# Two cross-attention and feed-forward layers on eight cores: first rows normalised by VectorE, loads and warm-up products placed anew, last outputs in two parts, turns redone

## The chip, the cores and the metric

The kernel runs on the 8 cores of one Trainium2 chip. Each core gets 4 of the 32 sequences and shares nothing with the others; the host only lays out the inputs. The metric is the device time in microseconds of the slowest core.

## What is computed

```python
x = x + xattn0(layernorm(x), ctx)      # 16 heads of 16, 77 context rows per sequence, softmax, Wo, biases
x = x + ffn0(layernorm(x))             # rows to 8 bits by their largest magnitude, weights to -1/0/1 by their mean
                                       # magnitude; 256 -> 1024, depthwise conv of 3 along the sequence, silu, -> 256
x = x + xattn1(layernorm(x), ctx)
x = x + moe1(layernorm(x))             # router: sigmoid, best 2 of 4 groups, best 4 of 16 experts; each expert
                                       # silu(x w1) * (x w3), then w2, weighted; plus one shared expert
```

`x` is (32, 256, 256), `ctx` is (32, 77, 256), all float32.

## The kernel before

A core works on its 1024 rows as two streams of 512 rows, stream 0 and stream 1 (a digit at the end of a tile's name). Each stream has four PSUM banks A to D and its own SBUF tiles. A stream is a list of steps (`front_steps`, `stream_steps`), and every engine runs through the steps of both streams, in an order written out by hand: `TURNS` has for each engine a string of digits, each saying which stream goes on to its next `yield` (`merge`). So an engine's instructions stand in one fixed order; semaphores tie the engines together, and an engine that waits holds up everything behind it, of the other stream too.

The steps at the start, of which the text speaks:

- `ln`: VectorE takes row statistics of `xin` (`tile_stats` L951, `layernorm_stats` L954 to 962: mean and variance, then `neg_mean` and `var_eps`), GpSimd makes `rstd` by a power (L1282) and `shift` (L1284), ScalarE writes the normalised rows `xn` in four tiles (L835).
- `keys` (L530): the context times Wk into bank C, four matmuls; ScalarE reads it into `kT` (L822), GpSimd spreads it over the heads into `kblk` (L1310). `vals` (L541): the context times Wv into bank D, then VectorE adds the bias (`v_keys`, L1092) and SyncE sends it out to DRAM and back as `v_rows`.
- `xT` (L509): eight transposes of `xn` into banks A and B, which ScalarE copies to `xnT` (L766). `q` (L573): two halves of two matmuls, each into a bank of its own.
- `sc` (L592): scores of 6, 6 and 4 heads of a tile of 128 rows, alternately into banks A and B. VectorE takes the maxima (L1103) and subtracts them on the way out (L1109), ScalarE takes exponents (L783) in two parts, one of 924 columns and one of 308, and only when both are done may TensorE transpose the probabilities (`pt`, L605). `av` (L619) multiplies by the values. The bank of a score chunk is free again only after VectorE's subtraction.

`load_ffn` on ScalarE's queue fetches the feed-forward weights (2 MB) right after the first normalisation; `ternary` rounds them, and its four products of column sums (L554, `wsum`) are a mark at about an eighth of the span. Then come the feed-forward steps, the second attention, the router and 17 experts per stream: `h1` and `h3` (L732), `y` (L746) into banks C and D of the stream, and at the end `out`: VectorE adds both banks to `xr` (L1266) and SyncE stores them (L482) in two pairs.

Of the kernel before, what the change touches and what calls it, by code (L numbers as in the profile page):

```python
# [43 lines left out]
LAG = 2  # L44
CHUNK = 2
# [29 lines left out]
def front_steps():  # L75
# [20 lines left out]
    steps = [("ln", 0), ("keys", 0), ("kblk", 0), ("vals", 0), ("xT", 0), ("q", 0)]  # L96
# [21 lines left out]
def stream_steps(g):  # L118
# [5 lines left out]
    for n in range(SPLIT_SLOTS):  # L124
# [9 lines left out]
    "sp": "01010110001111000001010011001001010110100101011110001110011",  # L134
    "pe": "0010100100110011010101101000110010011100000000100100101101100001100100000110100110111011111111101100"
           "1100000000010010100110111111111001011010000011010100000000000001000110010100010001110111101110110011"
           "1101110100110111101100111111111011000010010111010110000001010100101101101001110001110111110101001011"
           "0000101010011001101101001011011100011110011",
    "act": "0000110011101001101001010010010101010001010010101111011101000100001000000100001001111111111111111100"
           "0000000000001011000011001011010111100101111011011101111110100101001100100101000011010010101010110011"  # L140
           "1001011111001101110010000101101001100011111000110011010011000000000010111111111111",
    "dve": "0000111100000001111101000100010100010000101010000000001011100101011001100010011000011101000001011100"
           "0011110001111110001010100010001000001001000010110000010010100011101000101011101111010101010111111111"
           "1111111101000101001010001010000000000000011101101011110111111100101111001111010111101100011110111100"
           "0000000000001111111111111110000001101001110001011101101101100010110100101010110101010110000000000000"
           "00000000000111111111111111111111111",
    "pool": "0101010010000000001000011110001111001000000110101001011001011011101011010010011010110011010110010010"
           "0000000111111011111",
# [49 lines left out]
def build(nc, dram):  # L198
    ctx = ExitStack()
    with ctx:  # L200
# [49 lines left out]
        class Stream:  # L250


            def __init__(self, g):
# [3 lines left out]
                def own_sem(name):  # L257
                    return sem(f"{name}{g}")
# [104 lines left out]
                self.s_ready = own_sem("s_ready")  # L363
                self.sc2_ready, self.q2_ready, self.mhi_ready = own_sem("sc2_ready"), own_sem("q2_ready"), own_sem("mhi_ready")
# [36 lines left out]
        def _(sp):  # L401
# [88 lines left out]
        def _(pe):  # L490
# [25 lines left out]

            def program(st):
                bank, bank_full = st.bank, st.bank_full
                for s in st.steps:
# [43 lines left out]
                    elif what == "q":  # L563
# [4 lines left out]
                        for o, b in enumerate("DC"):  # L568
# [7 lines left out]
                    elif what == "sc":  # L576
# [5 lines left out]
                        if t == 0 and c == 0:  # L582

                            both_read(st, "CD", ("q", l))
# [149 lines left out]
                    elif what == "y":  # L734
# [19 lines left out]
        def _(act):  # L754
# [53 lines left out]
            def program(st):  # L808
                bank = st.bank
                for s in st.steps:  # L810
# [14 lines left out]
                    elif what in ("ln", "lnf", "mln"):  # L825
# [3 lines left out]
                        src = st.xin if s == ("ln", 0) else st.xr  # L829
                        if s == ("ln", 0):  # L830
                            for half in range(2):
                                act.wait_ge(st.x_in[half], 16)
# [577 lines left out]
```

## Time and profile before

| | us |
|---|---|
| runs, median of 3 | 369.3 (366.97 to 385.07) |
| the profiled execution, its own time | 367.16 |
| its span on the slowest core | 364.7 |
| spans of its 8 cores | 361.7 to 364.7 |
| busy on the core of the page: TensorE, VectorE, ScalarE, GpSimd | 330.1, 233.9, 178.2, 168.4 |

The profile page is of the slowest core, and its span runs from the first to the last instruction of that core; the execution's own time is 2.5 us longer. TensorE is busy for nine tenths of it, and the question in each stretch is whether it is busy or waits for another engine.

### The profile page before, as it was taken

The numbers are of one execution on the slowest core, as the hardware profiler recorded it, in microseconds if no ns is written. First come the engines' busy times: TensorE is split into PE (matmuls) and PEld (weight loads), VectorE is DVE, ScalarE is ACT, GpSimd is POOL, SyncE is SP. The second block draws the span as 40 slices with busy tenths as digits, with TensorE's granted clock in tenths as the row PEclk, the third lists the DMA queues.
The fourth block names the chain that finished last, engine by engine and source line by source line (L and its number), as shares of the span: only waits on it lengthen the run. The fifth ranks groups of instructions, "written<-read, shape, count | busy, mean of one in ns | idle before, by whom it ended". The sixth has DMA issues, their size and how long they took to land.

```text
span 364.3 us, 5288 instructions; the slowest of 8 cores (361.7 to 364.7 us)
## 1 busy us (share of the span) xinstructions
PE 330.1 (91%) x1924; PEld 270.5 (74%) x1924; DVE 233.9 (64%) x493; ACT 178.2 (49%) x304; POOL 168.4 (46%) x130
## 2 busy tenths in 40 slices
PE   0999999999676868989999989999999999999995
PEld 0756889977465553676889857898888988898885
DVE  1438988677989989887767675344444634555323
ACT  1465346256875414465675562545444444435440
POOL 0197179312221128069000112497556767666781
PEclk9999999999989696999999999999999999999998
DMA  7996100000464000000011503442836155571003
GB/s 138 274 163 140 29 3 0 2 0 2 44 146 140 2 0 1 2 1 3 0 45 43 175 0 120 88 177 53 253 114 235 55 164 153 183 227 69 2 0 115
DMA packets 33444, 30.58 MB, mean 84 GB/s; under 512 B 22354, under 2 KB 25452, under 8 KB 33420
## 3 DMA queue, kind: packets, MB, share of 16 engines
q1 hardware_dynamic: 31620, 27.32, 27.2%
q10 hardware_dynamic: 1800, 2.94, 3.0%
q8 instruction: 15, 0.25, 0.3%
q14 instruction: 9, 0.07, 0.1%
HBM read 28.51 MB, written 1.74 MB: 83 GB/s over the span
## 4 chain that ended last, share of the span: by engine, by line
PE 72%; DVE 17%; ACT 5%; DMA 2%; issue 2%; POOL 1%; DVEq 0%; ACTq 0%; POOLq 0%
PE bank_A L732 13%; PE bank_B L732 12%; PE bank_D L619 8%; PE bank_D L746 7%; PE bank_C L746 7%; PE bank_C L605 4%; PE bank_A L592 4%; PE bank_B L592 4%; PE bank_B L645 2%; DVE arena L974 2%; DMA att_w<-in_att_w 2%; DVE am_block L981 2%; PE bank_D L573 2%; PE bank_C L573 1%; DVE arena L1201 1%
## 5 line engine op out<-in xcount | busy, mean ns | idle before, releaser
L1236 DVE TENSOR_TENSOR w_lo<-raw_w,w_hi 128x768 fp32r<-128x768 f32 x34 | 46.6, 1384 | 45.3 <-ACT w_hi L896 45.3
L1354 POOL TENSOR_TENSOR u_lo<-arena,u_hi 128x512 fp32r<-128x512 f32 x34 | 45.5, 1344 | 29.7 <-ACT u_hi L925 29.5
L1348 POOL TENSOR_TENSOR arena<-arena 128x512 f32<-128x512 f32 x32 | 47.4, 1488 | 22.9 <-ACT arena L916 22.9
L1282 POOL TENSOR_TENSOR rstd<-var_eps,neg_half 128x4 f32<-128x4 f32 x8 | 8.1, 1014 | 94.4 <-DVE var_eps L962 94.4
L925 ACT ACTIVATE u_hi<-arena 128x512 fp32r<-128x512 f32 x34 | 21.2, 629 | 57.8 <-DVE arena L1260 55.6
L766 ACT ACTIVATE arena<-bank_C 128x512 f32<-128x512 f32 (+2 forms) x50 | 25.7, 526 | 45.2 <-PE bank_C L605 40.8
L1260 DVE TENSOR_TENSOR arena<-arena,bank_B 128x512 f32<-128x512 f32 x34 | 22.9, 683 | 33.4 <-POOL arena L1348 21.6
L619 PEld LDWEIGHTS bank_D<-vals,arena 128*128 128x128 f32 (+1 forms) x320 | 38.9, 192 | 2.6 <-DVE arena L1120 1.5
L619 PE MATMUL bank_D<-vals,arena 128*128 128x51 f32 (+3 forms) x320 | 39.2, 269 | 1.2 <-DVE arena L1120 1.2
L896 ACT ACTIVATE w_hi<-raw_w 128x768 fp32r<-128x768 f32 x34 | 28.2, 838 | 5.2 <-PE bank_D L746 5.1
L732 PE MATMUL bank_A<-xmT_hi,w_hi 128*128 128x512 f32 x68 | 27.1, 399 | 0.3 <-ACT arena L916 0.3
L732 PE MATMUL bank_A<-xmT_hi,w_lo 128*128 128x512 f32 x68 | 26.7, 393 | 0.0
L732 PE MATMUL bank_B<-xmT_hi,w_hi 128*128 128x512 f32 x68 | 26.6, 391 | 0.0
L732 PE MATMUL bank_B<-xmT_hi,w_lo 128*128 128x512 f32 x68 | 26.6, 391 | 0.0
L732 PE MATMUL bank_A<-xmT_lo,w_hi 128*128 128x512 f32 x68 | 26.5, 389 | 0.0
L732 PE MATMUL bank_B<-xmT_lo,w_hi 128*128 128x512 f32 x68 | 26.5, 389 | 0.0
L605 PEld LDWEIGHTS bank_C<-ident,arena 128*128 128x128 f32 (+1 forms) x160 | 19.2, 140 | 9.4 <-issue 2.2
L916 ACT ACTIVATE arena<-bank_A 128x512 f32<-128x512 f32 x34 | 19.7, 591 | 12.6 <-PE bank_A L732 12.3
L605 PE MATMUL bank_C<-ident,arena 128*128 128x128 f32 (+1 forms) x160 | 24.5, 275 | 0.3 <-ACT arena L783 0.2
L783 ACT ACTIVATE arena<-arena 128x924 f32<-128x924 f32 (+1 forms) x32 | 21.8, 712 | 4.4 <-DVE arena L1109 4.4
L1339 POOL TENSOR_TENSOR arena<-arena 128x510 f32<-128x510 f32 x8 | 10.3, 1292 | 29.1 <-DVE arena L974 29.1
L592 PE MATMUL bank_A<-arena 128*128 128x308 f32 (+2 forms) x64 | 21.4, 439 | 1.2 <-ACT arena L766 1.0
(172 smaller groups left out, 830.5 us busy)
## 6 DMA issues: line engine op xcount, KB each, us to landing
raw_w<-in_moe_w SPq DMA_DIRECT2D x34, 384.0 KB, 4.7
arena<-comb_rows SPq DMA_DIRECT2D x16, 512.0 KB, 6.2
raw_w<-in_ff_w ACTq DMA_DIRECT2D x4, 512.0 KB, 6.9
att_w<-in_att_w SPq DMA_DIRECT2D x6, 256.0 KB, 4.4
xin<-in_x SPq DMA_DIRECT2D x4, 256.0 KB, 7.2
out<-xr SPq DMA_DIRECT2D x4, 256.0 KB, 2.3
v_rows_scratch<-v_keys SPq DMA_DIRECT2D x4, 154.0 KB
v_rows<-v_rows_scratch SPq DMA_DIRECT2D x8, 72.0 KB, 3.1
```

The source lines that it names most:

```text
L592: mm = nc.tensor.matmul(bank[b][:, (lo - h0) * CTX:(hi - h0) * CTX], st.qT[:, o, t * P:(t + 1) * P], st.kblk[:, seq, o, lo - 8 * o:hi - 8 ...
L605: mm = nc.tensor.transpose(bank["C"][0:n, j * P:(j + 1) * P], st.prob[:, t % 2, r:r + n], ident[:])
L619: mm = nc.tensor.matmul(bank["D"][:, lo * VW:(hi + 1) * VW], st.probT[0:n, i, :], st.vals[0:n, t // (T // NB), c, 0:hi - lo + 1, :].rearra ...
L732: mm = nc.tensor.matmul(bank[b][:], w[:, k, :], x[:, k, :], start=j == 0, stop=j == 3 * KD - 1)
L746: mm = nc.tensor.matmul(st.yb[t // 2][:, t % 2 * D:(t % 2 + 1) * D], u[:, n % 2, t * P:(t + 1) * P], st.w2(w, n), start=n == 0 and j == 0 ...
L766: return nc.scalar.activation(out, src, func, **kw).then_inc(st.bank_free[b], 1)
L783: nc.scalar.activation(part, part, ACT.Exp, scale=HD ** -0.5).then_inc(st.p_ready, 1)
L896: nc.scalar.activation(st.w_hi[:, n % SPLIT_SLOTS, :], st.raw[:, n % RAW_SLOTS, :], ACT.Copy).then_inc(st.hi_ready, 1)
L1236: nc.vector.tensor_tensor(st.w_lo[:, n % SPLIT_SLOTS, :], st.raw[:, n % RAW_SLOTS, :], st.w_hi[:, n % SPLIT_SLOTS, :].bitcast(F32), ALU.su ...
L1260: nc.vector.tensor_tensor(st.m_t[:, n % 2, :], st.m_silu[:, n % 2, :], bank["B"][:], ALU.mult).then_inc(bank_free["B"], 1)
L1348: nc.gpsimd.tensor_tensor(st.m_silu[:, n % 2, :], st.m_silu[:, n % 2, :], st.comb_b[:, c % 2, j, :], ALU.mult).then_inc(st.u_ready, 1)
L1354: nc.gpsimd.tensor_tensor(st.u_lo[:, n % 2, :], st.m_t[:, n % 2, :], st.u_hi[:, n % 2, :].bitcast(F32), ALU.subtract).then_inc(st.ulo_read ...
```

## The change

- The first normalisation (`ln` of layer 0) is done by VectorE: four subtract-and-multiply operations of 128x256 per stream with mean and `rstd`. `neg_mean`, `shift` and ScalarE's four operations are gone there; the other three normalisations are as before.
- TensorE multiplies a tile of ones by itself 28 times (128x128 each, into bank B of stream 1, which nobody reads) before its first step.
- The step list begins `keys`, `ln`, `kblk`, `xT`, `vals`, `q`, where it was `ln`, `keys`, `kblk`, `vals`, `xT`, `q`.
- `rowmask` is issued three places earlier on SyncE's queue; `load_ffn` comes after ScalarE's copies of the first transposes.
- `q` fills C first, then D; the first score chunk waits for the reading of C alone, the second for that of D.
- GpSimd may change stream between the two sequences of `kblk`.
- Of the last outputs, the first pair waits for a new semaphore that TensorE raises when half of the last `y` is done.
- All five strings of `TURNS` are new.

```diff
+WARMUP = 28
-    steps = [("ln", 0), ("keys", 0), ("kblk", 0), ("vals", 0), ("xT", 0), ("q", 0)]
+    steps = [("keys", 0), ("ln", 0), ("kblk", 0), ("xT", 0), ("vals", 0), ("q", 0)]
...
-    "sp": "01010110001111000001010011001001010110100101011110001110011",
+    "sp": "01010111000101100001100001101001011010101100101101101100011",
...
             sp.dma_start(headmask[:], dram["headmask"]).then_inc(headmask_in, 16)
+            sp.dma_start(rowmask[:], dram["rowmask"]).then_inc(rowmask_in, 16)
             for st in streams[1:]:
...
-            sp.dma_start(rowmask[:], dram["rowmask"]).then_inc(rowmask_in, 16)
...
+            pe.wait_ge(dve_setup, 1)
+            for _ in range(WARMUP):
+                nc.tensor.matmul(streams[-1].bank["B"][:, 0:P], ones[:], ones[:], start=True, stop=True)
...
-                        for o, b in enumerate("DC"):
+                        for o, b in enumerate("CD"):
...
-                        if t == 0 and c == 0:
-
-                            both_read(st, "CD", ("q", l))
+                        if t == 0 and c < 2:
+
+                            both_read(st, "CD"[c], ("q", l))
...
+                            if n == NE - 1 and t == 1:
+                                mm.then_inc(st.y_first, 1)
...
-                    elif what in ("ln", "lnf", "mln"):
+                    elif what in ("ln", "lnf", "mln") and s != ("ln", 0):
...
-                        if s == ("ln", 0) and st is streams[0]:
-                            load_ffn()
...
+                        if s[1] == 0 and st is streams[0]:
+                            load_ffn()
...
+                        if s == ("ln", 0):
+                            yield
+                            dve.wait_ge(st.rstd_ready, 1)
+                            for t in range(T):
+                                nc.vector.tensor_scalar(st.xn[:, t, :], st.xin[:, t, :], st.mv[:, t, 0:1], st.rstd[:, t:t + 1],
+                                                        ALU.subtract, ALU.mult).then_inc(st.xn_ready, 1)
...
-                        yield
-                        dve.wait_ge(st.y_done, NE)
                         for pair in range(2):
+                            yield
+                            if pair == 0:
+                                dve.wait_ge(st.y_first, 1)
+                            else:
+                                dve.wait_ge(st.y_done, NE)
...
                         for b in range(NB):
+                            if b:
+                                yield
```

TensorE at the start of the program, before. `ctxT` is the context, `att_w` the attention weights, `xn` the normalised rows, `arena` holds the transposed rows, queries and keys:

```order
L530 MATMUL bank_C0<-ctxT0,att_w 128x154 x4
L541 MATMUL bank_D0<-att_w,ctxT0 77x256 x4
L530 MATMUL bank_C1<-ctxT1,att_w 128x154 x4
L509 MATMUL bank_A0<-ident,xn0 128x128
...
L541 MATMUL bank_D1<-att_w,ctxT1 77x256 x4
L573 MATMUL bank_D0<-arena0,att_w 128x512 x2
L573 MATMUL bank_C0<-arena0,att_w 128x512 x2
L509 MATMUL bank_A1<-ident,xn1 128x128
...
L592 MATMUL bank_A0<-arena0 128x462
L592 MATMUL bank_B0<-arena0 128x154
L592 MATMUL bank_B0<-arena0 128x308
L573 MATMUL bank_D1<-arena1,att_w 128x512 x2
```

The same place now:

```order
L521 MATMUL bank_B1<-ones 128x128 x28
L536 MATMUL bank_C0<-ctxT0,att_w 128x154 x4
L511 MATMUL bank_A0<-ident,xn0 128x128
...
L547 MATMUL bank_D0<-att_w,ctxT0 77x256 x4
L536 MATMUL bank_C1<-ctxT1,att_w 128x154 x4
L579 MATMUL bank_C0<-arena0,att_w 128x512 x2
L579 MATMUL bank_D0<-arena0,att_w 128x512 x2
L598 MATMUL bank_A0<-arena0 128x462
L511 MATMUL bank_A1<-ident,xn1 128x128
...
L547 MATMUL bank_D1<-att_w,ctxT1 77x256 x4
L579 MATMUL bank_C1<-arena1,att_w 128x512 x2
...
L598 MATMUL bank_A1<-arena1 128x462
```

The first transposes moved ahead of the first values, the first score chunk of stream 0 ahead of the transposes of stream 1, and the second chunk of stream 0 behind all queries and the first chunk of stream 1.

VectorE at the first scores, before (`mx` the maxima, `arena` the probabilities):

```order
L1103 TENSOR_REDUCE mx0<-bank_A0 128x6
L1109 TENSOR_TENSOR arena0<-bank_A0,mx0 128x462
L1103 TENSOR_REDUCE mx0<-bank_B0 128x6
L1109 TENSOR_TENSOR arena0<-bank_B0,mx0 128x462
L1103 TENSOR_REDUCE mx0<-bank_A0 128x4
L1109 TENSOR_TENSOR arena0<-bank_A0,mx0 128x308
L1103 TENSOR_REDUCE mx0<-bank_B0 128x6
L1103 TENSOR_REDUCE mx1<-bank_A1 128x6
```

And now:

```order
L1114 TENSOR_REDUCE mx1<-bank_A1 128x6
L1120 TENSOR_TENSOR arena1<-bank_A1,mx1 128x462
L1120 TENSOR_TENSOR arena0<-bank_A0,mx0 128x462
L1114 TENSOR_REDUCE mx0<-bank_B0 128x6
L1114 TENSOR_REDUCE mx1<-bank_B1 128x6
L1120 TENSOR_TENSOR arena1<-bank_B1,mx1 128x462
L1120 TENSOR_TENSOR arena0<-bank_B0,mx0 128x462
L1114 TENSOR_REDUCE mx0<-bank_A0 128x4
L1114 TENSOR_REDUCE mx1<-bank_A1 128x4
L1120 TENSOR_TENSOR arena1<-bank_A1,mx1 128x308
L1120 TENSOR_TENSOR arena0<-bank_A0,mx0 128x308
```

The maxima of stream 0's first chunk stand ahead of these rows, but its subtraction now stands behind both operations of stream 1's first chunk, and the two streams alternate from there.

At the end TensorE's last groups were, before, `h1` and `h3` of stream 1's last expert, two `y` of stream 0, and two `y` of stream 1; now one of stream 0's `y` stands between that `h1` and that `h3`.

## Rows read from the trace of the kernel before

**Rows 1.** Cores: span and mean granted TensorE clock of three of the eight.

```profile
core 1: 361.7 us, clock 0.995
...
core 3: 364.3 us, clock 0.974
core 4: 364.7 us, clock 0.980
```

**Rows 2.** Windows of core 4: busy time of PE, PEld, DVE, ACT, POOL, then granted clock.

```profile
35.00:70.00 35.00, 35.00 (x255) 31.17 (x256) 29.25 (x59) 16.20 (x31) 19.01 (x10) 1.00 0.02 4
...
135.00:160.00 25.00, 22.56 (x107) 14.04 (x106) 20.66 (x44) 11.33 (x20) 10.09 (x11) 0.80 0.01 1
...
220.00:340.00 120.00, 120.00 (x684) 104.73 (x683) 57.23 (x79) 54.03 (x87) 76.35 (x55) 1.00 0.47 144
```

**Rows 3.** Chain of work that ended last, core 4: start, length, what.

```profile
11.29 3.70 PE bank_D L541 x8
...
17.22 1.73 PE bank_D L541 x8
18.95 1.72 PE bank_D L573 x4
...
24.21 0.78 PE bank_B L592 x4
...
71.62 1.05 PE bank_C L530 x8
...
83.03 0.11 PE bank_A L509
...
139.27 3.75 PE bank_D L573 x4
```

**Rows 4.** Timeline of core 4, first 26 us: start, length, engine, line, tiles.

```profile
7.24 2.39 PE L530 MATMUL bank_C<-ctxT,att_w 128*128 128x154 f32 x8 [7.24 <-DMA att_w<-in_att_w]
...
8.27 0.16 DVE L962 TENSOR_SCALAR var_eps<-mv 128x4 f32<-128x4 f32 x1
8.59 1.01 POOL L1282 TENSOR_TENSOR rstd<-var_eps,neg_half 128x4 f32<-128x4 f32 x1 [8.15 <-DVE var_eps L962]
...
24.25 0.64 DVE L1103 TENSOR_REDUCE mx<-bank_A 128x6 f32<-128x462 f32 x1 [4.44 <-PE bank_A L592]
...
24.92 0.64 DVE L1109 TENSOR_TENSOR arena<-bank_A,mx 128x462 f32<-128x462 f32 x1
25.48 0.63 DVE L1103 TENSOR_REDUCE mx<-bank_B 128x6 f32<-128x462 f32 x1
```

**Rows 5.** Timeline of VectorE, core 4, at the quantising of stream 1.

```profile
93.67 1.14 DVE L1156 TENSOR_SCALAR xn<-xn,inv 128x256 f32<-128x256 f32 x4
```

**Rows 6.** Groups by line and form: the second exponent; count, busy, mean ns, idle before.

```profile
L783 ACT ACTIVATE arena<-arena 128x308 f32<-128x308 f32 x16 | 7.2, 455 | 2.6 <-DVE arena L1109 2.6
```

**Rows 7.** Timeline of VectorE, core 3, the end of the first statistics.

```profile
10.76 0.17 DVE L962 TENSOR_SCALAR var_eps<-mv 128x4 f32<-128x4 f32 x1
```

**Rows 8.** Timelines of TensorE: first `pt` and `wsum` of core 4, `wsum` of core 3.

```profile
31.11 0.60 PE L605 MATMUL bank_C<-ident,arena 128*128 128x128 f32 x4
...
45.74 0.51 PE L554 MATMUL bank_A<-wsum,ones 128*128 128x2 f32 x4
...
45.58 0.51 PE L554 MATMUL bank_A<-wsum,ones 128*128 128x2 f32 x4
```

**Rows 9.** Windows of core 4 before and in its spell at the lower clock.

```profile
132.00:134.00 2.00, 0.00 (x0) 0.00 (x0) 2.00 (x15) 0.00 (x0) 0.00 (x0) 1.00 0.00 0
...
136.00:138.00 2.00, 1.82 (x8) 1.16 (x8) 2.00 (x4) 1.51 (x4) 2.00 (x3) 0.50 0.01 4
```

**Rows 10.** Timeline of core 4 at the end: the last `u_lo` and the last additions.

```profile
357.25 1.29 POOL L1354 TENSOR_TENSOR u_lo<-arena,u_hi 128x512 fp32r<-128x512 f32 x1 [1.46 <-ACT u_hi L925]
...
360.48 0.69 DVE L1266 TENSOR_TENSOR xr<-bank_C,xr 128x512 f32<-128x512 f32 x1 [1.59 <-PE bank_D L746]
361.09 0.68 DVE L1266 TENSOR_TENSOR xr<-bank_D,xr 128x512 f32<-128x512 f32 x1
```

More of the change, by code:

```diff
@@ L147 @@
[L147 to L148 removed]
+    "sp": "01010111000101100001100001101001011010101100101101101100011",
+    "pe": "0001000111110101100011100000010011011010000000001100010101010111011000010001010011111001111111101100"
+           "1010000001000010101011101111111010110010000011001100000000000001000011100010101000101001101111111001"
+           "1111101101011011110110011111111011000010010101111010010001000110011101011001011100111101101010010001"
+           "0110001011100110101011101101100010010101011",
@@ new lines @@
+    "act": "0000101111100011001000101000101001011010001010111101110100010000000101000010100111111011111111100000"
+           "0000000010101100001100110001000111111111101011111011111010010100011110000010110100001101011011011001"
+           "1010111011100001010101000110101001110101111001010001101010010000000111110111100111",
+    "dve": "0000011110111001100110001001010010000010001010000010100100001010110010111000100011100010100000001111"
+           "0000111100011110100101110100001000001010000100001110000001000010111001001010111101111110101000111111"
+           "1111111101110001010011001000100000000000011001101101010001111011111111101101111110011101000111101111"
+           "0000000000000011111111111111100001000111001110010111011010010011000110011110110010010110100101000000"
+           "00111001111000111101100101110100111",
@@ L149 @@
+    "pool": "0011010100010000000010000111100001101110100010010101010011101010110110101001010010011010110111100001"
+           "0101011000111010101",
 }
@@ L824, in program @@
                         a.then_inc(st.bank_free["C"], 1)
-                    elif what in ("ln", "lnf", "mln"):
+                    elif what in ("ln", "lnf", "mln") and s != ("ln", 0):
                         yield
                         ln = LN_INDEX[s]
[L829 to L832, printed above, removed]
-                        act.wait_ge(st.rstd_ready, 2 * (ln + 1))
+                        act.wait_ge(st.rstd_ready, 2 * ln + 1)
                         for t in range(T):
-                            nc.scalar.activation(st.xn[:, t, :], src[:, t, :], ACT.Identity, bias=st.shift[:, t:t + 1],
+                            nc.scalar.activation(st.xn[:, t, :], st.xr[:, t, :], ACT.Identity, bias=st.shift[:, t:t + 1],
                                                  scale=st.rstd[:, t:t + 1]).then_inc(st.xn_ready, 1)
-                        if s == ("ln", 0) and st is streams[0]:
-                            load_ffn()
                     elif what == "oT":
@@ L848, in program @@
                             read_out(st, b, s, st.xnT[:, k, :], bank[b][:])
+                        if s[1] == 0 and st is streams[0]:
+                            load_ffn()
                     elif what == "q":
                         yield
-                        for o, b in enumerate("DC"):
+                        for o, b in enumerate("CD"):
                             if o:
@@ L951, in tile_stats, with layernorm_stats @@
                     st.links.mark(nc.vector.bn_stats(st.stats[:, t, :], src[:, t, :]))
-            def layernorm_stats(st):
+            def layernorm_stats(st, first):
                 st.links.wait()
@@ L959, in layernorm_stats @@
                 st.links.wait()
-                nc.vector.tensor_scalar(st.neg_mean[:], st.mv[:, :, 0], -1.0, None, ALU.mult).then_inc(st.var_ready, 1)
+                if not first:
+                    nc.vector.tensor_scalar(st.neg_mean[:], st.mv[:, :, 0], -1.0, None, ALU.mult).then_inc(st.var_ready, 1)
                 nc.vector.tensor_scalar(st.var_eps[:], st.mv[:, :, 1], EPS, None, ALU.add).then_inc(st.var_ready, 1)
@@ L1076, in program @@
                             yield
-                        yield from layernorm_stats(st)
+                        yield from layernorm_stats(st, s == ("ln", 0))
+                        if s == ("ln", 0):
[4 more added lines that the diff above has]
+                                                        ALU.subtract, ALU.mult).then_inc(st.xn_ready, 1)
                     elif what == "vals":
@@ L1280, in program @@
                         ln = LN_INDEX[s]
-                        pool.wait_ge(st.var_ready, 2 * (ln + 1))
+                        pool.wait_ge(st.var_ready, 2 * ln + 1)
                         nc.gpsimd.tensor_tensor(st.rstd[:], st.var_eps[:], neg_half[:], ALU.pow).then_inc(st.rstd_ready, 1)
-                        pool.wait_ge(st.rstd_ready, 2 * ln + 1)
-                        nc.gpsimd.tensor_tensor(st.shift[:], st.neg_mean[:], st.rstd[:], ALU.mult).then_inc(st.rstd_ready, 1)
+                        if ln:
+                            pool.wait_ge(st.rstd_ready, 2 * ln)
+                            nc.gpsimd.tensor_tensor(st.shift[:], st.neg_mean[:], st.rstd[:], ALU.mult).then_inc(st.rstd_ready, 1)
                     elif what == "ternary" and s[1] > FF_PIECES:
```

13 lines of the change are left out of this document (1 added, 12 removed).

## The prediction

> **What bounds the kernel now.** Read the cores first. They end within 3 us of each other and the slowest is core 4, with core 3 half a microsecond behind; both have a mean clock some two hundredths below core 1 [rows 1]. Then the windows. From 35 to 70 us TensorE is busy all of the time, and from 220 to 340 us again, with VectorE, ScalarE and GpSimd well below it: there the sum of the matmuls is the time, and a saving made earlier is passed on whole. From 135 to 160 it is not full and ran at a granted clock of 0.80 [rows 2]. Then the chain at the start: on core 4 it is the first `vals`, 3.70 us for eight matmul records where the same eight take 1.73 later, in the same stream of work [rows 3]. So TensorE began at half its rate (1.2 instead of 2.4 GHz), and what stands in front of 11.29 us is only the first `keys` [rows 4]. The change works on two places: the first 32 us and the last 4.
>
> **The warm-up products.** 28 matmuls of 128 columns. At the lower level a `vals` matmul of 256 columns takes 3.70/4 = 0.92, so one of 128 takes 0.46; at the upper level 1.73/8 = 0.22 [rows 3]. All at the lower level they last 12.9 us, all at the upper 6.1. They start at about 1 us, behind VectorE's memset of the ones. On core 4 the level rose about when the 3.70 us row ended; by that row I take 4 us low (8.7 products) and 19.3 at 0.22: 8.2 us, so they end at 9.3. The first `keys` on core 4 could start at 7.24 and now starts 2 us later, but takes 1.05 instead of 2.39 [rows 3, 4] and ends at 10.3 instead of 9.6. Nothing hides this but the next wait, for `xn0`.
>
> **The first normalisation.** `rstd` ends 1.33 us after VectorE starts `var_eps` [rows 4]. Then VectorE needs a start (0.1) and four operations of 128x256; four of that kind of shape, with a column per row as factor, took 1.14 [rows 5]. With 0.3 for the last pair of transposes the first `vals` can start 2.9 us after `var_eps`: at 11.2 on core 4, where the weights for it land at 11.29 anyway, so V = 11.3. On core 3 the rows of x land later, `var_eps` starts at 10.76 [rows 7] and V = 13.7. Before, `vals` did not stand behind `xT` and core 3 used this time. If the new operation costs like a plain copy or twice as much, V moves by 0.5 down or 1.1 up on such a core. VectorE has nothing else to do then. ScalarE is freed of four operations, and its six load issues now stand behind the transposes' copies, ahead of its reading of `q`; TensorE has two `q` halves and a `vals` in hand meanwhile, so I cost them at nothing, at worst 1 us of waiting in front of the first scores. `rowmask`'s earlier issue delays stream 1's rows by less than 1 us, and these have some 2 us to spare behind stream 0's work on VectorE.
>
> **From V to the first `pt`.** Durations at the upper level: `vals` 1.73, `keys` 1.05, a half of `q` 1.72, a full score chunk 0.78, eight transposes 8 x 0.11 [rows 3]. In the new order TensorE has, from V, `vals`, `keys`, two halves of `q`, one chunk, transposes, `vals`, two halves, one chunk of stream 1: 14.0 us. Now VectorE: its maxima of stream 1's first chunk can only start there, and stream 0's subtraction stands behind it. From that point to the subtraction that completes tile 0 are eleven operations, with starts 0.67 apart where one needs the one before it and 0.56 otherwise [rows 4], less for the four of 308 columns (0.4 to 0.5): 5.9 us with the last one's length. Then ScalarE's 0.46 [rows 6] and the handing over: the first `pt` at V + 20.6. TensorE's work from V to there is 18.2 us, so it waits 2.4 us in this stretch, where the old order had none, and another 0.4 before stream 1's first `pt`, whose exponent is queued behind stream 0's copy. On core 4 that is 31.9 against 31.11 before [rows 8], but two score chunks more are done by then (1.3 us). From the old `pt` to `wsum` are 14.6 us [rows 8], of which 0.4 was idle; so now 12.9 + 0.4, and `wsum` stands at V + 33.9: core 4 at 45.2 against 45.74, core 3 at 47.6 against 45.58. The start gains 0.5 on core 4 and loses 2.0 on core 3: what the clock gives is spent on waiting for `xn0` and on the alternating order of VectorE. Bounds: without the 2.8 us of waiting core 4 gains 3.3 and core 3 gains 0.8; with VectorE's starts all at 0.67 both are 0.7 worse.
>
> **The middle.** To 70 us and from 220 on TensorE is full, and the new order has the same products. Between, VectorE's order differs in places of one or two rows; I take zero. Nearest row for a bound: the 2.4 us by which TensorE falls short of the window 135 to 160 [rows 2]; 2 us either way.
>
> **The end.** The pair of bank C no longer waits for the last half of `y`: VectorE's second addition starts where the first did, 361.09 - 360.48 = 0.6 earlier [rows 10]. Against it, the last `h3` of stream 1 is later by one group of `y`; GpSimd's last `u_lo` (1.29) then ends about when TensorE wants it, a wait of 0.1 to 0.3. The end gains 0.5, between 0 and 0.7.
>
> **Sum.** Core 3: 364.3 + 2.0 - 0.5 = 365.8. Core 4: 364.7 - 0.5 - 0.5 = 363.7. The slowest is now a core with late rows of x, at 365.8. The execution's own time was 367.16 for a span of 364.7, 2.5 more: 368.3. That is 1.1 above the profiled execution and 1.0 below the median of the runs shown; a measurement of this kernel tells about 2% (7.4 us) from no change, so this is no change.
>
> **Rivals.** *The start's gain lands.* If VectorE's alternating does not hold TensorE (its starts are closer, or x lands early on every core), the slowest core is core 3 with -0.8 - 0.5, 363.0, and the time 365.5; with x early everywhere 364.7 - 3.3 - 0.5 + 2.5 = 363.4. For it: VectorE is idle 4.44 us ahead of its first maxima [rows 4]. Against it: its order is fixed, and eleven operations are eleven operations.
>
> *The spell at the lower clock in the middle goes.* On core 4 TensorE did nothing from 132 to 134, and from 134 on the granted clock was 0.50, the lower level [rows 9]; two matmuls of `q` took 3.75 instead of 1.72 [rows 3]. A redone order that keeps TensorE busy there saves that 2.0 and some tenths: 368.3 - 2.3 = 366.0. For it: core 1 has a clock of 0.995 and the shortest span [rows 1]. Against it: TensorE waits there for the maxima of both streams, and these rows hardly moved.
>
> *Slower: the upper level is lost before it is used.* Where x lands late (core 3), TensorE does `keys` at once and then has only eight transposes, spread over 2 to 3 us, until V. If the level falls there, as it fell after the idle stretch at 132 to 134 [rows 9], `vals` takes 3.70 again and `keys` 2.39: with part of `q` the lower level costs 2.5 us, and the time is 370.8. It decides where that gap is longer than the gap of 1.7 us that core 4 had between its first `keys` and `vals`. The Trainium skill, in "TensorE: Matmul & The Clock Gate", Part 4 (PE-mode transpose), says that transposes do not count as busy for the clock; by that rule the gap on core 3 would be as good as idle and this rival would come true there. The same page, Part 1, has the idle state as the throttled one, which the half rate of the first rows agrees with.
>
> *The order of the middle costs or gives more than 2 us*: VectorE, full in that window, would show it; 366 or 371.
>
> **Numbers.** Forecast 368.3, own range 366.5 to 369.5: 0.45. The start's gain lands, 363.4 to 365.5: 0.2. The spell goes, 366.0: 0.12. The level is lost, 370.8: 0.13. The middle, 366 or 371: 0.1. The range that holds eight in ten: 363.4 to 371.4. Faster by over 2% needs both gains and a slow median before, 0.05; slower by over 2% needs the lost level and a bad middle together, 0.04; the rest within, 0.91.
>
> **What would show it.** The first `vals` at 11.3 on early cores and 13.5 or more on late ones, in 1.7 us; about 2.4 us of TensorE idle between the first scores and the first `pt`, put down to VectorE's subtractions; `wsum` at V + 33.9; TensorE full to 70 us; VectorE's last two additions in the end a half microsecond apart from `y`'s. The prediction is wrong if TensorE is full between the first scores and the first `pt`, if `vals` takes 3.7 us, or if the windows from 70 to 160 move by more than 2 us.

## The result and the profile after

Three runs of the changed kernel took 374.66, 374.74 and 376.25 us, median 374.7, against 369.3 before. The ratio to before is 1.018, with a 95% interval from 1.014 to 1.023. The change makes the kernel 1.8% slower; the interval leaves open whether it is more or less than 2%. Forecast was 368.3 us, at most 371.4.

The profiled execution is the slowest of the three, 376.25 us. The comparisons leave out executions in which the cores of one die ran at a lower clock; three of the runs below (e9 to e11) had too few others for a ratio and are read by the profile, e10 and e11 by the six cores other than 2 and 3 behind the first `wsum`.

The cores of the kernel after, with span and mean granted clock:

```profile
core 0: 366.9 us, clock 0.975
core 1: 369.5 us, clock 0.976
core 2: 365.8 us, clock 0.981
core 3: 371.2 us, clock 0.972
core 4: 369.5 us, clock 0.972
core 5: 370.0 us, clock 0.971
core 6: 374.5 us, clock 0.967
core 7: 366.9 us, clock 0.981
```

In [rows 1] the spans lie within 3 us and core 1 has a clock of 0.995. Now they lie 9 us apart, and no core has more than 0.981 in any of the three executions. (In the kernel before, between one and six of the eight cores have 0.985 or more, depending on the execution.) So there are two questions: what sets the cores apart, and what took the upper clock level from all of them.

The first is answered at the start. VectorE, GpSimd and TensorE of core 6, from the timeline of each (start, length, engine, line, tiles):

```profile
10.69 0.17 DVE L967 TENSOR_SCALAR var_eps<-mv 128x4 f32<-128x4 f32 x1
12.05 3.29 DVE L1087 TENSOR_SCALAR xn<-xin,mv,rstd 128x256 f32<-128x256 f32 x4 [1.19 <-POOL rstd L1296]
```

```profile
12.43 2.44 POOL L1327 TENSOR_TENSOR arena<-kT,headmask 128x616 f32<-128x616 f32 x2 [0.42 <-ACT kT L830]
```

```profile
12.61 0.30 PE L511 MATMUL bank_A<-ident,xn 128*128 128x128 f32 x1 [1.09 <-DVE xn L1087]
...
13.85 0.33 PE L511 MATMUL bank_A<-ident,xn 128*128 128x128 f32 x1 [0.83 <-DVE xn L1087]
...
15.08 0.33 PE L511 MATMUL bank_A<-ident,xn 128*128 128x128 f32 x1 [0.79 <-DVE xn L1087]
...
15.75 3.50 PE L547 MATMUL bank_D<-att_w,ctxT 128*77 128x256 f32 x8
```

The four normalisations took 3.29 us, and not 1.14 as their nearest row did [rows 5]. GpSimd's two `kblk` operations (1.2 us each) run in the same 3 us. TensorE's transposes follow one by one with waits between, and `vals` starts at 15.75, 5.06 us behind `var_eps` where 2.9 was forecast, and at the lower level. The same on core 0, where x lands early:

```profile
8.25 0.17 DVE L967 TENSOR_SCALAR var_eps<-mv 128x4 f32<-128x4 f32 x1
9.62 1.38 DVE L1087 TENSOR_SCALAR xn<-xin,mv,rstd 128x256 f32<-128x256 f32 x4 [1.20 <-POOL rstd L1296]
...
17.36 4.09 DVE L1087 TENSOR_SCALAR xn<-xin,mv,rstd 128x256 f32<-128x256 f32 x4 [1.13 <-POOL rstd L1296]
```

```profile
10.95 2.43 POOL L1327 TENSOR_TENSOR arena<-kT,headmask 128x616 f32<-128x616 f32 x2 [1.37 <-ACT kT L830]
...
17.64 7.30 POOL L1327 TENSOR_TENSOR arena<-kT,headmask 128x616 f32<-128x616 f32 x6 [0.31 <-ACT kT L830]
```

Stream 0's four are done when `kblk` begins (1.38 us); stream 1's, beside six operations of `kblk`, take 4.09. Over all cores and both streams the four took 1.38, 2.29, 3.2 to 3.3 or 4.09 us, in steps of 0.9. On core 6 one operation, by its own record, took 400 ns at least and 1421 at most; the step is about three quarters of a `kblk` operation.

The second question is answered in the windows. Core 6 (busy time of PE, PEld, DVE, ACT, POOL, then granted clock), to read beside [rows 2], and TensorE's timeline there:

```profile
35.00:70.00 35.00, 33.01 (x222) 26.85 (x222) 31.19 (x63) 17.45 (x31) 21.22 (x13) 1.00 0.21 46
...
135.00:160.00 25.00, 19.27 (x94) 11.68 (x92) 21.03 (x48) 6.57 (x11) 10.88 (x9) 0.79 0.00 1
220.00:340.00 120.00, 118.09 (x668) 101.16 (x669) 59.89 (x109) 55.38 (x89) 74.12 (x53) 1.00 0.46 142
```

```profile
142.93 1.16 PE L664 MATMUL bank_D<-ident,inv 128*128 128x128 f32 x8 [1.71 <-DVE inv L1203]
146.63 0.45 PE L511 MATMUL bank_A<-ident,xn 128*128 128x128 f32 x1 [2.54 <-ACT xn L839]
...
149.72 3.75 PE L579 MATMUL bank_C<-arena,att_w 128*128 128x512 f32 x4 [1.01 <-ACT arena L774]
153.26 3.01 PE L579 MATMUL bank_D<-arena,att_w 128*128 128x512 f32 x4
```

Of the 2.0 us that TensorE lacks from 35 to 70, 1.6 lie before 40, as this core's first `pt` comes only at 40.11; the 1.9 that it lacks from 220 to 340, where the kernel before has none, were not followed up. What matters here lies between.

Here `inv` holds the scales by which stream 1's feed-forward rows are rounded to 8 bits; the step `sbc` (L664) is the four short products that spread them over the partitions. TensorE has three waits in a row (1.71, 2.54 and 1.01 us), with two short groups between them, and then works through `q` of layer 1 at half rate. Before, the waits were 2.6 to 2.9, at most 0.9, and 1.0 to 1.1 us; cores 0, 3, 4 and 7 did `q` at half rate and cores 1, 2, 5 and 6 took 1.96 us for its first half. Now all eight do it at half rate, in whole or in part. The order of VectorE explains the wait of 2.54: stream 0's last row statistics, whose `var_eps` stood just ahead of stream 1's `inv`, now have their `var_eps` 1.4 us behind it. Core 0, before and then after:

```profile
134.35 0.16 DVE L962 TENSOR_SCALAR var_eps<-mv 128x4 f32<-128x4 f32 x1
134.42 0.17 DVE L1192 TENSOR_SCALAR inv<-inv 128x4 f32<-128x4 f32 x1
```

```profile
135.64 0.16 DVE L1203 TENSOR_SCALAR inv<-inv 128x4 f32<-128x4 f32 x1
...
137.03 0.16 DVE L967 TENSOR_SCALAR var_eps<-mv 128x4 f32<-128x4 f32 x1
```

Read by the mark `wsum`, which on core 6 came at 53.18 (45.0 to 47.2 over the cores before, two of them in [rows 8]), each run splits into a start and a rest. "First `wsum`" and "rest" (span less `wsum`) in this table are of the profiled execution, over the cores:

| kernel | ratio to before (95%) | first `wsum` | rest, mean |
|---|---|---|---|
| before | 1 | 45.0 to 47.2 | 316.4 to 319.0, 317.6 |
| after | 1.018 (1.014, 1.023) | 47.3 to 53.2 | 318.4 to 321.3, 319.6 |
| e1 after, old order of the rest | 1.009 (1.005, 1.014) | 47.2 to 52.2 | 316.1 to 317.9, 317.0 |
| e2 before, new order of the rest | 1.012 (1.009, 1.015) | 45.0 to 46.9 | 321.9 to 324.3, 323.0 |
| e3 after, first `kblk` held | 1.013 (1.008, 1.018) | 47.5 to 51.2 | 318.6 to 321.2, 319.7 |
| e4 before, 28 products in front | 0.997 (0.993, 1.000) | 43.7 to 48.5 | 316.4 to 320.2, 318.2 |
| e5 after, one `vals` forward | 1.015 (1.009, 1.021) | 47.2 to 54.4 | 318.3 to 321.4, 319.8 |
| e6 before, products in one wait | 0.999 (0.998, 1.001) | 45.1 to 47.5 | 317.5 to 320.1, 319.0 |
| e7 before, VectorE normalises | 1.003 (1.001, 1.005) | 46.7 to 48.4 | 317.4 to 320.3, 319.1 |
| e8 after, no products in front | 1.016 (1.012, 1.019) | 47.5 to 51.7 | 318.4 to 321.8, 319.8 |
| e9 after, statistics forward | none | 47.0 to 53.4 | 317.6 to 319.2, 318.5 |
| e10 after, `kblk` of both held | none | 44.9 to 47.6 | 319.3 to 321.1, 320.1 |
| e15 before, waits filled (e11 is the same kernel) | 0.988 (0.984, 0.992) | 44.5 to 46.9 | 315.7 to 316.6, 315.9 |
| e12 = e10 with e1 | 0.995 (0.993, 0.998) | 44.7 to 47.4 | 317.0 to 318.9, 318.0 |
| e13 after, waits filled | 1.009 (1.006, 1.013) | 47.5 to 53.1 | 316.1 to 318.2, 317.2 |
| e14 = e12, waits filled | 0.992 (0.988, 0.995) | 44.9 to 47.7 | 316.0 to 317.5, 316.8 |

The mean rest of a kernel moves from one execution to the next with the number of cores at half rate: the kernels that have the old code and orders behind the start have 317.6, 318.2 and 319.1 (before, e4, e7), those with the new 319.6 to 320.1 (after, e3, e8, e10).

### The profile page after: what moved, and what is told of

It is laid out like the page before. It is cut to its first block, busy times and chain, and to the rows that moved or that the text cites. A ratio compares the mean times of both kernels' runs of the same rounds, so it can differ in the third digit from the quotient of the medians.

```text
span 374.5 us, 5394 instructions; the slowest of 8 cores (365.8 to 374.5 us)
## 1 busy us (share of the span) xinstructions
PE 342.7 (92%) x1980; PEld 277.9 (74%) x1980; DVE 238.5 (64%) x499; ACT 175.2 (47%) x296; POOL 169.5 (45%) x128
## 4 chain that ended last, share of the span: by engine, by line
PE 66%; DVE 21%; ACT 5%; POOL 3%; DMA 2%; issue 2%; POOLq 0%; SPq 0%; DVEq 0%
PE bank_A L738 11%; PE bank_B L738 11%; PE bank_D L625 8%; PE bank_C L752 6%; PE bank_D L752 6%; PE bank_C L611 4%; PE bank_A L598 4%; PE bank_B L598 3%; PE bank_B L651 3%; DVE am_block L986 3%; DVE arena L979 2%; DMA xin<-in_x 2%; PE bank_C L579 2%; DVE xn L1087 2%; PE bank_D L547 2%
## 5 line engine op out<-in xcount | busy, mean ns | idle before, releaser
L1247 DVE TENSOR_TENSOR w_lo<-raw_w,w_hi 128x768 fp32r<-128x768 f32 x34 | 44.0, 1300 | 34.0 <-ACT w_hi L900 33.9
L1371 POOL TENSOR_TENSOR u_lo<-arena,u_hi 128x512 fp32r<-128x512 f32 x34 | 48.1, 1420 | 31.1 <-ACT u_hi L929 31.1
L1365 POOL TENSOR_TENSOR arena<-arena 128x512 f32<-128x512 f32 x32 | 45.1, 1419 | 22.2 <-ACT arena L920 17.3
L929 ACT ACTIVATE u_hi<-arena 128x512 fp32r<-128x512 f32 x34 | 21.3, 631 | 54.4 <-DVE arena L1271 48.6
```

The lines of the kernel that those rows point to most:

```text
L1247: nc.vector.tensor_tensor(st.w_lo[:, n % SPLIT_SLOTS, :], st.raw[:, n % RAW_SLOTS, :], st.w_hi[:, n % SPLIT_SLOTS, :].bitcast(F32), ALU.su ...
L1365: nc.gpsimd.tensor_tensor(st.m_silu[:, n % 2, :], st.m_silu[:, n % 2, :], st.comb_b[:, c % 2, j, :], ALU.mult).then_inc(st.u_ready, 1)
L1371: nc.gpsimd.tensor_tensor(st.u_lo[:, n % 2, :], st.m_t[:, n % 2, :], st.u_hi[:, n % 2, :].bitcast(F32), ALU.subtract).then_inc(st.ulo_read ...
```

## The experiments

**Start or rest.** The five orders were cut behind stream 0's first attention: e1 has the kernel after up to there and the old orders behind it, e2 the kernel before with the new orders behind it. The edit is in the strings of turns alone.

> The kernel after, with all five orders as they are up to the end of stream 0's first attention and the old orders behind that. If the loss comes from the start alone (first wsum 2 to 7 us later than before, by core), the first wsum stays at 47 to 53 us and the time at 374 to 375. If 2 to 4 us of it come from the redone order of the middle (windows 100 to 160 us at a clock of 0.52 to 0.76 on all cores now), the spans behind wsum fall back to 316.4 to 318.7 us and the time to 371 to 372.

> The kernel before, start and order included, with the new orders behind the end of stream 0's first attention. If the start alone is to blame, 369 (ratio 1.00). If the order of the middle is to blame for 2 to 4 us, 371 to 373, with two stretches at the lower clock between 120 and 160 us on every core.

e1 takes away about half of the loss, 1.018 to 1.009, and its rest falls by 2.6 us. e2 puts 1.2% on the kernel before without touching its start. So the loss has two halves, and neither is the start alone.

e2's rest, 323.0, is 3.4 above that of the kernel after with the same orders. Only the orders are the same: e2 has the old code of `q` and of the last outputs, so its scores wait until both halves of `q` are read. e2, core 1, and then the kernel after, core 5:

```profile
146.10 1.88 PE L563 MATMUL bank_C<-arena,att_w 128*128 128x512 f32 x4
148.76 1.04 PE L582 MATMUL bank_A<-arena 128*128 128x462 f32 x2 [0.78 <-ACT arena L756]
```

```profile
150.32 1.88 PE L579 MATMUL bank_D<-arena,att_w 128*128 128x512 f32 x4
152.04 0.94 PE L598 MATMUL bank_A<-arena 128*128 128x462 f32 x2
```

That is 2.66 us from the second half of `q` to the scores against 1.72, and the same once more in stream 1. From TensorE's last product to the end of the span e2 takes 4.5 us and the kernel after 3.7. Together this is 2.7 of the 3.4 us; the remaining 0.7 is not explained. e1 has the new code of both, so against it, and not against the kernel before, the new orders are to be priced: 319.6 less 317.0 is 2.6 us.

**`kblk` and the normalisation.** e3 holds only stream 0's first `kblk` behind stream 0's normalisation; e10 holds the others behind stream 1's too:

```diff
                         for b in range(NB):
                             if b:
                                 yield
+                            if s[1] == 0:
+                                pool.wait_ge(streams[0 if st is streams[0] and b == 0 else 1].xn_ready, T)
```

> The kernel after, with GpSimd's first kblk operations waiting until stream 0's four normalisations are done. If kblk stretches them (1.38 us alone, 2.3 to 3.3 beside kblk), they take 1.4 us on every core and the first vals starts at var_eps + 2.9 to 3.0 everywhere, 0.9 to 1.8 us earlier on cores 1 and 3 to 6; the time falls by 1 to 2 us to 373, and by more where the clock level is then kept. If their length has another cause (landing of x, VectorE's own queue), nothing of it changes: 374.7.

> The kernel after, with GpSimd's kblk of both streams behind VectorE's normalisation of both (stream 0's first half behind stream 0's alone). If the two engines exclude each other there, stream 1's four operations take 1.4 instead of 4.1 us, and the first pt comes at V + 20.6 to 21 instead of V + 22.8 on cores at the upper level; the time is 1 to 2 us below that of the run with stream 0's alone held (1.0130), ratio 1.008 to 1.011. If kblk then comes too late for stream 1's scores or GpSimd's vals, the gain is eaten: 1.013.

In e3 stream 0's four operations take 1.38 us on all eight cores and `vals` starts at `var_eps` + 3.1 to 3.4. On the late cores 0, 2 and 5 that is 13.6 to 13.8 us, where the kernel after had 15.75 to 16.55 on its late cores. Stream 1's still take 4.09 and keep TensorE for 3.1 us from its first scores to stream 1's `vals`; on cores 2, 5, 6 and 7 this `vals` then takes 3.0 to 3.6 us instead of 1.89, and the first `pt` comes 24.4 behind V and not 22.8. So the collision in stream 1 can cost the clock level too, and e3's slowest cores are such ones. The ratio falls from 1.018 to 1.013, though the two intervals overlap. In e10 both are free. GpSimd's six operations take 7.15 us for 7.30, though on core 0 they end 1.0 us later. VectorE and then GpSimd of core 0 in e10:

```profile
9.70 1.38 DVE L1087 TENSOR_SCALAR xn<-xin,mv,rstd 128x256 f32<-128x256 f32 x4 [1.19 <-POOL rstd L1296]
...
17.22 1.38 DVE L1087 TENSOR_SCALAR xn<-xin,mv,rstd 128x256 f32<-128x256 f32 x4 [1.13 <-POOL rstd L1296]
```

```profile
18.77 7.15 POOL L1329 TENSOR_TENSOR arena<-kT,headmask 128x616 f32<-128x616 f32 x6 [1.59 <-DVE xn L1087]
```

From V, the start of `vals`, the first `pt` comes after 20.4 us on seven of the cores and `wsum` after 33.45 (21.0 and 34.06 on core 7). Stream 1's `vals` takes 1.89 on all eight. In the kernel after it was 22.8 and 35.9 on core 0. Those 2.4 us are stream 1's normalisation. In the executions that can be compared e10 took 368.97 and 369.12 us; e9, with the collision and on the same chip, took 372.62 to 374.34. The collision is shown: the only edit is that GpSimd waits for VectorE's normalisation. The Trainium skill, in "SBUF — State Buffer", section "Who interferes with whom", says that a `tensor_scalar` of VectorE that uses both of its ports and an operation of GpSimd shut each other out for the whole instruction. The rows agree that an operation that meets one waits for it: an operation of 350 ns becomes one of 1300 beside operations of 1200. That the ports are the reason is the page's; no run here shows it.

**One part alone, one part gone.** e7 is the kernel before with VectorE normalising (`load_ffn` then waits for it), e4 the kernel before with the products in front, e8 the kernel after without them.

```diff
-WARMUP = 28
+WARMUP = 0
...
+                        if s == ("ln", 0):
+                            dve.wait_ge(st.rstd_ready, 1)
+                            for t in range(T):
+                                nc.vector.tensor_scalar(st.xn[:, t, :], st.xin[:, t, :], st.mv[:, t, 0:1], st.rstd[:, t:t + 1],
+                                                        ALU.subtract, ALU.mult).then_inc(st.xn_ready, 1)
```

> The kernel before with one part of the change alone: VectorE normalises the first rows, directly behind its var_eps, with all orders as before. GpSimd makes both rstd before kblk there, so stream 0's four operations run alone: 1.4 us; stream 1's meet kblk: 4.1 us if kblk stretches them, 1.4 us if not. As TensorE has vals and keys of both streams in hand, either way within 1 us: 369 (ratio 0.998 to 1.004).

> The kernel before with the 28 products of ones in front and nothing else. If the upper level is reached and held through keys and vals, vals takes 1.7 to 1.9 us instead of 3.7 on all cores: 1 to 2 us faster, 367.5 to 368.5. If the products are only in the way of keys, or the level is lost in the gap behind keys, 369 to 370.

> The kernel after without the 28 products. keys starts at 7.2 to 9.9 us at half rate (2.4 us). If the products are worth what they cost, vals and keys at half rate cost 1 to 3 us on early cores and the time rises to 375 to 377; if the level is lost in front of vals on late cores anyway, their time is the same, 374 to 375, as the slowest core sets it.

e7: stream 0's four take 1.38, stream 1's 4.99 on every core, as `kblk` starts just before them there and each of the four waits; 0.3% slower. e4: `vals` takes 1.95 us on all cores instead of 2.6 to 3.7, and `wsum` comes at 43.7 to 44.1 on cores where x lands early; but on cores 0 and 6 TensorE then waits ahead of `q` (2.1 us on core 0), falls to the lower level, and `wsum` comes at 48.4. The slowest core decides, so little is left. In e8 the time is that of the kernel after, within the intervals: the products in front are worth nothing there. With them `keys` is done at full rate, so `kblk` begins earlier and meets the normalisation. Without them stream 0's four take 1.38 on six of eight cores and V is at `var_eps` + 3.7 to 4.0 where x lands late, against 5.1 to 5.3 on the late cores 3, 5 and 6 of the kernel after.

**One place of the order.** e5 moves one turn of TensorE, e9 orders ten turns of VectorE as before. Of the steps, `ffh` is a piece of the hidden feed-forward layer, `mx` the row maxima of it, `w2` the second feed-forward product. Their order, with the stream's digit ahead, `-` as in the kernel after and `+` as in the run:

```
e5, TensorE
- 1 keys, 0 ffh 2, 1 vals, 0 ffh 2, 0 ffh 3
+ 1 keys, 1 vals, 0 ffh 2, 0 ffh 2, 0 ffh 3
e9, VectorE, from 1 ffh 9
- 1 ffh, 1 ffh, 1 mx, 1 mx, 0 w2, 1 mx, 0 w2, 1 mx, 0 w2, 0 ln, 0 ln
+ 1 ffh, 0 w2, 1 ffh, 0 w2, 1 mx, 0 w2, 1 mx, 0 ln, 1 mx, 0 ln, 1 mx
```

> The kernel after with one turn of TensorE moved: stream 1's second vals stands again ahead of the first half of ffh 2, as before the change. If VectorE's idle 1.67 us at 93.2 to 94.9 us (core 0) is paid in full, because VectorE is the bound from there to about 140 us, the idle goes and the time falls by 1.7 us, ratio 1.0182 to 1.0137. If it is covered (TensorE or the clock level bounds the middle), the time stays at 374.7.

> The kernel after with VectorE's order in one place as before: stream 0's last two additions and row statistics (w2, ln 1) stand again between the steps of stream 1's maxima (mx), instead of behind them. If the later statistics are what costs the middle (var_eps 1.3 us behind inv instead of 0.1 ahead, so q at wsum + 95.3 to 96.6 instead of 93.4 to 95.0, and always at half rate), q starts 1.5 to 1.7 us earlier, some cores keep the upper level, and the time falls by 1.5 to 3 us, ratio 1.010 to 1.014. If the loss is spread over the whole order, it stays within 0.5 us of 374.7.

In e5 the gain did not come. Its interval cannot tell the forecast 1.014 from 1.018, but the trace can: VectorE's idle 1.67 us ahead of `v_keys` is gone, 1.19 us of idle stand behind it instead, for ScalarE's product of the next `ffh`, and the rest is 319.8, where it was 319.6. e9 gives less than was expected: `q` starts 0.9 earlier (`wsum` + 94.4 for 95.3 at the earliest), not 1.5 to 1.7, and at half rate on every core; the rest falls by 1.1. TensorE of core 4 in e9 shows where the gain went:

```profile
138.41 1.16 PE L654 MATMUL bank_D<-ident,inv 128*128 128x128 f32 x8 [2.57 <-DVE inv L1193]
140.43 0.30 PE L501 MATMUL bank_A<-ident,xn 128*128 128x128 f32 x1 [0.86 <-ACT xn L829]
...
143.51 3.75 PE L569 MATMUL bank_C<-arena,att_w 128*128 128x512 f32 x4 [1.01 <-ACT arena L764]
```

The wait ahead of the transposes fell from 2.54 to 0.86 and the one ahead of `inv` rose from 1.71 to 2.57.

**Holding the clock level.** TensorE multiplies ones in its waits, into a bank that it has just claimed and that the following products overwrite. e6 does it ahead of stream 1's `sbc` alone; e11 and e15 (one kernel) also ahead of stream 0's `q` of both layers and of its second `xT`, with the 28 products in front and the outputs in two parts; e13 fills the waits of the middle in the kernel after.

```diff
                         claim(st, "D", s)
+                        if st is streams[1]:
+                            for _ in range(FILL):
+                                nc.tensor.matmul(bank["D"][:, 0:P], ones[:], ones[:], start=True, stop=True)
+                        pe.wait_ge(st.sc2_ready, 1)
```

> The kernel before with ten products of ones (2.2 us) in the idle stretch ahead of stream 1's spreading of the scales (sbc), about 131.5 to 134 us. If the level of the clock falls because TensorE is idle there, the spell from 134 us on goes on every core, spans on cores that had it fall by 2 us or more to 316.4 behind wsum, and the time falls by 2 us, 0.994. If the level has another cause, nothing changes or TensorE is 0.5 us later.

> The kernel before, all orders as they were, with the 28 products in front, the last outputs in two parts, and products of ones wherever TensorE waits ahead of a stretch that was seen at half rate: 5 ahead of stream 0's q of both layers, 3 ahead of its second xT, 10 ahead of stream 1's sbc. If the level falls only because TensorE does no products there, q of layer 1 takes 1.9 us on every core, all spans end at 316.4 behind wsum (now 316.4 to 319.0), wsum comes at 43.7 to 45.6, and the time is 362 to 365, ratio 0.985 to 0.993. If the products do not hold the level, 367 to 369.

> The kernel after with products of ones in its waits around stream 0's second normalisation: 10 ahead of stream 1's sbc, 10 ahead of stream 0's second xT, 5 ahead of its second q. If the middle's loss is the clock level, q takes 1.9 us on all cores instead of 3.4 to 3.75, and the spans behind wsum fall from 318.4 to 321.3 to 316 to 318.5: 2 to 2.5 us, ratio 1.011 to 1.013. What stays above 316.4 is the order itself (q at wsum + 95.3 instead of 93.4). If nothing holds the level, 1.018.

> The kernel before with products of ones in front and in its waits and the last outputs in two parts, timed (its first look showed q of layer 1 at the full rate on all cores and undisturbed spans of 360.4 to 362.5): 365 to 366, ratio 0.985 to 0.992. If late cores lose the level again, 0.995.

e6 changed nothing. Its TensorE timeline, core 0, tells why:

```profile
132.85 2.50 PE L659 MATMUL bank_D<-ones 128*128 128x128 f32 x20 [0.26 <-DVE am_block L985]
135.23 1.16 PE L662 MATMUL bank_D<-ident,inv 128*128 128x128 f32 x8
137.25 0.30 PE L510 MATMUL bank_A<-ident,xn 128*128 128x128 f32 x1 [0.86 <-ACT xn L839]
...
140.19 3.75 PE L574 MATMUL bank_D<-arena,att_w 128*128 128x512 f32 x4 [1.11 <-ACT arena L770]
```

The wait is full and the transposes now run at the upper level, but behind it only transposes stand until `q`, and `q` still takes 3.75 us. With products ahead of the transposes and of `q` as well, e15, core 4:

```profile
135.38 1.16 PE L675 MATMUL bank_D<-ident,inv 128*128 128x128 f32 x8
136.38 0.83 PE L510 MATMUL bank_A<-ones 128*128 128x128 f32 x6
137.31 0.33 PE L515 MATMUL bank_A<-ident,xn 128*128 128x128 f32 x1
...
139.06 1.28 PE L579 MATMUL bank_D<-ones 128*128 128x128 f32 x10
140.34 1.95 PE L587 MATMUL bank_D<-arena,att_w 128*128 128x512 f32 x4
```

Either half of `q` takes 1.96 us at most on all eight cores, in e11, e13 and e15 alike, and all cores of e15's profiled execution have a clock of 0.993 or more (0.985 or more in its others). The Trainium skill, in "TensorE: Matmul & The Clock Gate", Part 4 (PE-mode transpose), says that transposes do not count as busy for the clock in the way that other products do; e6 agrees with it, as its level fell with nothing but transposes and two short waits ahead of `q`.

In e13 the rest falls from 319.6 to 317.2 us. How much of the new orders' loss that is, two pairs tell (e13 and e14 differ also in the start, which the rest leaves out, and by seven products of ones). With the level lost at `q` on all cores the new orders have 320.1 (e10) and the old 318.0 (e12), 2.1 apart; with the level held they have 317.2 (e13) and 316.8 (e14), 0.4 apart. So most of the loss behind `wsum` needs the lost level. But the number of cores at half rate is not the whole of it, as e12 has all eight too. How the later `q` and the low level add up there was not worked out.

e15 is 1.2% faster than before. Its parts were not timed one by one: its rest is 1.7 below that of the kernel before, of which 0.7 lies behind TensorE's last product (3.7 us to the end of the span for 4.4), where the outputs in two parts act.

**The sum.** e12 has e10's and e1's edits together, e14 the filled waits on top.

> The kernel after with two of its parts undone: kblk of both streams behind the normalisations, and the old orders behind stream 0's first attention. If these are the two causes and they add up (1.0182; the order behind cost 0.009, kblk of both streams 4 to 5 us of the start on late cores), V to the first wsum is 33.5 us, the rest 316 to 317.5 us behind wsum, spans 361 to 366, and the time 0.995 to 1.002 of before. If they do not add up, a further cause of 1 to 3 us is open and the ratio is 1.004 to 1.010.

> The kernel with kblk behind the normalisations and the old orders behind the first attention, and the same products of ones (3 ahead of the second xT) in the middle. By the sum: 1.5 to 2 us below the same kernel without them, 0.990 to 0.997 of before, with all cores at a clock of 0.99 and more. If the level is kept there already, the same as without.

e12 is at 0.995: with the collision and the new order of the rest undone nothing of the loss is left. e14, at 0.992, is faster than both kernels too, but not than e15, whose rest is 0.9 shorter; e14's late cores still have V 3.1 behind `var_eps`.

## Why the prediction was wrong

It put the slowest core at 365.8 us with late rows of x; core 6 has 374.5, with `var_eps` within 0.1 us of the late core it spoke of [rows 7]. The 8.7 us are 5.6 ahead of `wsum` (53.2 for 47.6) and 3.1 behind it (321.3 for 318.2). By its own steps:

- *The warm-up products* were about right: they end at 9.0 to 10.5 us over the cores (forecast 9.3), `keys` takes 1.22 to 1.29 us (1.05) and starts at 8.8 to 10.3. That `keys` done sooner brings GpSimd's `kblk` forward was not seen.
- *The first normalisation is the step that failed.* The four operations were priced at 1.14 us from [rows 5], with "VectorE has nothing else to do then" and at most 1.1 more. Alone they take 1.38. Beside `kblk` they take up to 3.3 in stream 0 (V 2.05 us late on core 6), outside the bounds. Rows 5 are from a stretch where GpSimd did nothing beside it. For stream 1 nothing was priced, as its rows were thought to be ready; there it was up to 2.7 us of stretching, of which 2.4 reached the first `pt` and `wsum` on core 0.
- *From V to the first `pt`* the step was right once the collision is gone: 20.4 us for 20.6, and `wsum` at V + 33.45 for 33.9 (e10). (Its durations of TensorE's work up to stream 1's first chunk add up to 13.8 us and not to 14.0, which changes nothing.) In the kernel after, it is 22.8 and 35.9 on core 0.
- *The rival of the lost level* came true on the late cores: `vals` at 3.5 to 3.6 us on cores 3, 5 and 6. It was given 0.13 and 2.5 us. The first `pt` of core 6 is 24.36 behind V, 1.55 more than on core 0. But it did not come by late x alone, as the rival had it. From the end of `keys` to V these three cores had 4.2 to 5.3 us. In e10 and e3, with late x and no collision in stream 0, that gap is 3.3 us at most, and `vals` takes 1.89 on every core. A gap like the long ones does not always lose the level: in e13 cores 0 and 5 kept it through 4.5 and 4.6 us. (The prediction reads the lower level "from 134 on" in [rows 9]; that row begins at 136, and from 134 to 136 core 4 had a mean of 0.74.)
- *The middle* was costed at zero, 2 us either way. The rest grew by 2.0 on the mean (319.6 for 317.6) and by 2.3 on the slowest core, although the end gained 0.6 in it; against e1 the new orders cost 2.6. This is the second step that failed. "These rows hardly moved" was wrong: the statistics moved behind the maxima, `q` starts later, and it runs at half rate on all cores, not on four. Of e13's 2.4 us, part is the spell that four cores had before: the old orders gain 1.2 by filled waits too (e12 to e14).
- *The end* was right. The second addition of core 6 starts 0.31 us behind the start of TensorE's last product (370.77 and 371.08), where on core 4 before it was 0.92: 0.6 gained.
- *ScalarE's loads and `rowmask`* cost nothing that shows.

So for core 6: 2.05 (stream 0's normalisation), 1.55 (level) and 2.0 (stream 1's, less the 0.4 that the rest of V to `wsum` was better than forecast) make the 5.6.

What stays open: 0.7 us of e2's longer rest; how the lost level makes the new orders 2.1 us dearer and not 0.4; and a step of about 1 us by which some cores reach the first `ffh` or `sbc` later than others (`wsum` + 41.9 against 41.0 in one, + 67.4 against 66.2 in the other) in most of the kernels.

## What to carry to other kernels

A duration taken from a stretch in which another engine was idle is not its duration where that engine works: ask what GpSimd runs beside every VectorE operation from SBUF to SBUF that is put on the path, and whether a faster step ahead brings the two together. In e6 two short waits of TensorE with only transposes between them still cost the level; in e13 and e15 products in all the waits kept it. So a change of order is to be judged by what stands in a row between two groups of other products, and cheap products in such waits can be worth more than the order (here 2.4 us of the rest in e13, against 0.4 between the two orders once the level is held). Marks on the path (here V, the first `pt`, `wsum`) tell a late start from a longer rest at once; with the slowest of eight cores as the metric, read them on all cores.

## What was not expected of the hardware

- VectorE's normalisation of 128x256 floats costs 0.35 us alone and 1.3 beside GpSimd's products of 128x616, in steps of 0.9 us for each operation that meets one; in e7 all four did, 4.99 us.
- The level of TensorE's clock fell around eight transposes at full rate with waits of 0.86 and 1.11 us around them (e6); the products just ahead did not keep it, products ahead of the transposes and behind them did (e15).
- The landing of x differs by up to 3.8 us, `var_eps` starting between 8.0 and 11.8 us, on other cores in each execution. The change made the time depend on it, as it put `vals` behind it.
